# Part of a mixture layer's last batches placed among the next attention's units

### What does this kernel compute?

```python
x = x + tanh(g_ffn[1]) * L1_ffn(layernorm(x))      # stage 3: second mixture layer
x = x + tanh(g_xattn[2]) * L2_xattn(layernorm(x), ctx, mask)   # stage 4
...
def L1_ffn(h):                       # 16 experts, head dimension 64
    rw = gating(h, sim_matrix, gates)                 # [b, t, 16]
    q = einsum('bte,bted->btd', rw, einsum('btc,ecd->bted', h, q_proj))
    k = einsum('bte,bted->btd', rw, einsum('btc,ecd->bted', h, k_proj))
    v = einsum('bte,bted->btd', rw, einsum('btc,ecd->bted', h, v_proj))
    scores = where(causal, einsum('bqd,bkd->bqk', q, k) / 8, -inf)
    attn = einsum('bqk,bkd->bqd', softmax(scores), v)
    mixed = attn[:, :, None, :] * rw[..., None]
    return einsum('bted,edc->btc', mixed, o_proj)
```

### What was edited?

Batch 3's small attention and mix steps, batch 2's mix steps after its first, and the layer norms and queries of stage 4's batches 1 to 3 move from the 18 tail places into steps 0 to 12 of stage 4; the tail has 6 places. OWN3 gives ScalarE 35 of the 64 slots instead of 39, 4 or 5 (once 3) of each tile's 8. GpSimd no longer adds the query and key parts of the two sums: TensorE multiplies both with the identity and accumulates. ScalarE takes over the copy of the transposed gates from VectorE. Residuals 2 and 3 use other banks.

```diff
-        OWN3 = ["AADAAADA", "AADAAADA", "ADAADADA", "ADADADAD", "ADAADADA", "ADADADAD", "ADAADADA", "ADADADAD"]
+        OWN3 = ["ADADADAD", "ADAADADA", "ADADADAD", "ADAADADA", "DADADADD", "ADAADADA", "ADADADAD", "ADAADADA"]
...
-        SLOTS3, TAIL3 = NT * PAIRS3, 18
+        SLOTS3, TAIL3 = NT * PAIRS3, 6
...
-        LATE_T, LATE_Q = {2: [4, 5], 4: [5, 6]}, {2: [6, 7], 4: [7, 8]}
+        LATE_T, LATE_Q = {2: [4, 5], 4: [6, 11]}, {2: [6, 7], 4: [7, 12]}
...
-        BP3 = [37, 40, 43, 46, 53, 56, 59, 62, 67, 68, 70, 71, 76, 77, 78, 79]
-        MIX3 = [38, 41, 44, 47, 54, 57, 60, 63, 68, 69, 72, 74, 77, 78, 79, 80]
-        OUT3 = [41, 44, 47, 50, 57, 60, 63, 66, 69, 70, 71, 74, 78, 79, 80, 81]
+        BP3 = [37, 40, 43, 46, 53, 56, 59, 62, 67]
+        MIX3 = [38, 41, 44, 47, 54, 57, 60, 63, 68]
+        OUT3 = [41, 44, 47, 50, 57, 60, 63, 66]
...
-                d = sumD3[:, t % 2, :]
-                tt(qk3[:, t % 2, :], sumP3[:, 0:2 * D1], d[:, 0:2 * D1], ALU.add).then_inc(sig["qk_sum"], 1)
...
-                tr(bank(QKBANK3)[:, j * P:(j + 1) * P], qk3[:, j, :], ident).then_inc(sig["qkT_mm"], 1)
+                o = bank(QKBANK3)[:, j * P:(j + 1) * P]
+                mm(o, sumP3[:, t % 2, 0:2 * D1], ident, start=True, stop=False)
+                mm(o, sumD3[:, t % 2, 0:2 * D1], ident, start=False, stop=True).then_inc(sig["qkT_mm"], 1)
...
                 for i in range(STEPS24):
+                    if s == 4:
+                        remainder_first3(i)
...
+                    if s == 4:
+                        remainder3(i)
...
+            def remainder3(i):
+                if i == 0:
+                    spread_gates3(9)
+                    outputs3(8)
+                    spread_gates3(10)
+                if i == 1:
+                    outputs3(9)
+                    spread_gates3(11)
+                    outputs3(10)
+                    queries_keys_transpose3(NT - 1)
+                if i == 2:
+                    scores3(NT - 2)
+                    scores3(NT - 1)
+                    ln_T(4, 1)
+                if i == 4:
+                    probs_transpose3(NT - 2)
+                if i == 5:
+                    attend3(NT - 2)
+                    attend3(NT - 1)
+                if i == 6:
+                    spread_gates3(12)
+                if i == 7:
+                    spread_gates3(13)
+                if i == 8:
+                    spread_gates3(15)
+                if i == 9:
+                    outputs3(14)
+                    outputs3(15)
+            def remainder_first3(i):
+                if i == 2:
+                    outputs3(11)
+                if i == 3:
+                    queries(4, 1)
+                if i == 5:
+                    probs_transpose3(NT - 1)
+                if i == 8:
+                    spread_gates3(14)
+                    outputs3(12)
+                    outputs3(13)
...
+            def remainder3(i):
+                if i == 0:
+                    mix3(9)
+                    mix3(10)
+                    ln_norm(4, 1)
+                if i == 1:
+                    mix3(11)
+                if i == 2:
+                    residual(3, 2, o=obank3(2), ready=("mix_used", 3 * E1 // 4))
+                    masked3(NT - 2)
+                if i == 3:
+                    masked3(NT - 1)
+                    ln_norm(4, 2)
+                if i == 4:
+                    normalise3(NT - 2)
+                    normalise3(NT - 1)
+                if i in (6, 7, 8):
+                    mix3(6 + i)
+                if i == 9:
+                    residual(3, 3, o=obank3(3), ready=("mix_used", B * E1 // 4))
+                if i == 10:
+                    ln_norm(4, 3)
```

More of the change, by code:

```diff
@@ L153, in flamingo_blocks @@
         U = kvb[:].rearrange("p b n -> p (b n)")[:, 0:2 * T].rearrange("p (k n) -> p k n", k=2)
-        pair16 = sb("pair16", [P, E1 * D1], F32R)
+        pairF, pair16 = twice("pair16", [P, E1 * D1])
         simn = sb("sim_n", [P, E1])
@@ L199, in flamingo_blocks @@
         spread3 = w1hi[:, E1 * 3 * D1:E1 * 4 * D1]
-        mixT = PT
         flat = S[:].rearrange("p k n -> p (k n)")
@@ L205, in flamingo_blocks @@
         sumD3 = flat[:, zat:zat + 6 * D1].rearrange("p (k n) -> p k n", k=2)
-        sumP3 = flat[:, zat + 6 * D1:zat + 9 * D1]
-        qk3 = flat[:, zat + 9 * D1:zat + 13 * D1].rearrange("p (k n) -> p k n", k=2)
+        sumP3 = flat[:, zat + 6 * D1:zat + 12 * D1].rearrange("p (k n) -> p k n", k=2)
         qT3, at = carve(0, B, T)
@@ L215, in flamingo_blocks @@
         s3, at = carve(at, 4)
+        spare, at = carve(at, 2 * T)
+        mixL = [pairF[:, 0:2 * T], pairF[:, 2 * T:4 * T], spare]
         SL = E2 * CAP2
@@ L242, in flamingo_blocks @@
             r1_mm r1_exp sel_set pos_mm gg_set ggT_mm gT_set mA mG h1 hg hg_used acc_evac
-            ss_set ss_pw l3_mm l3_sub l3_exp g3_set h3_lo w3_hi w3_lo z_act_mm z_dve_mm z_dve z_act z_sum qk_sum v3_set qkT_mm qk_set
+            ss_set ss_pw l3_mm l3_sub l3_exp g3_set h3_lo w3_hi w3_lo z_act_mm z_dve_mm z_dve z_act z_sum g3T_hi v3_set qkT_mm qk_set
             s3_mm s3_sub s3_exp s3_inv s3_norm PT3_mm PT3_set a3_mm a3_set pair_set g3T_mm g3T_set bp_mm mix_set mix_used
@@ L296, in flamingo_blocks @@
                   "normal": (27, 28), "scaled": (28, 29), "PT": (30, 31), "PTout": (31, 32), "attend": (33, 33), "aT": (34,)}
-        LAST3 = {"qkT": (12, 20), "qk": (21,), "scores": (22, 22), "masked": (22, 23), "exp": (23, 24),
-                 "normal": (25, 25), "scaled": (25, 25), "PT": (25, 26), "PTout": (26, 27), "attend": (27, 27), "aT": (28,)}
-        BP3 = [37, 40, 43, 46, 53, 56, 59, 62, 67, 68, 70, 71, 76, 77, 78, 79]
-        MIX3 = [38, 41, 44, 47, 54, 57, 60, 63, 68, 69, 72, 74, 77, 78, 79, 80]
-        OUT3 = [41, 44, 47, 50, 57, 60, 63, 66, 69, 70, 71, 74, 78, 79, 80, 81]
-        RES4, RSQRT4, LN4, LNT4, LNO4, Q4, QO4 = [52, 67], [6, 7], [62, 74], [66, 74], [67, 75], [69, 77], [70, 78]
+        LAST3 = {"qkT": (12, 99)}
+        BP3 = [37, 40, 43, 46, 53, 56, 59, 62, 67]
+        MIX3 = [38, 41, 44, 47, 54, 57, 60, 63, 68]
+        OUT3 = [41, 44, 47, 50, 57, 60, 63, 66]
+        RES4, RSQRT4, LN4, LNT4, LNO4, Q4, QO4 = [52, 67], [6, 7], [60], [66], [67], [68], [69]
         GATES5 = 8
@@ L357, in turn_bank @@
                 return 3
-            if s == 4 and b < 2:
-                return 2 + b
+            if s == 4 and b in (0, 2):
+                return 2 - b // 2
             return {0: 6, 0.5: 4, 1: 6}.get(s, 0) + b % 2
@@ L365, in turns3 @@
             for b in range(B):
-                at = (TURNS3 if b < B - 1 else LAST3)[what]
+                at = (TURNS3 if b < B - 1 else LAST3).get(what, ())
                 found += [b if len(at) == 1 else 2 * b + j for j in range(len(at)) if n == 2 * b * PAIRS3 + at[j]]
@@ L391, in bpbank3, with mixed3 @@
         def bpbank3(v):
-            return BPBANK3[v % 2 if v >= 8 else 0]
+            return QKBANK3 if v >= 12 else BPBANK3[v % 2 if v >= 8 else 0]
+        def mixed3(v):
+            return PT[:, v % 4, :] if v < 8 else mixL[v % 3]
         def obank3(b):
-            return PS[:, OBANK3 if b < B - 1 else ABANK3, 0:2 * C]
+            return PS[:, OBANK3[b], 0:2 * C]
         def qbank(s, b):
-            return 2 + b if s == 4 and b < 2 else b % 2
+            return {0: 2, 2: 1}.get(b, b % 2) if s == 4 else b % 2
         def bank7(n):
@@ L470, in sums3 @@
             def sums3(t):
-                first, sums = scaled3(t), summed3(t)
+                first, sums, o = scaled3(t), summed3(t), sumP3[:, t % 2, :]
                 for k in range(2, scaled3(t + 1) - first):
@@ L477, in sums3 @@
                         pool.wait_ge(sig["z_sum"], sums + k - 2)
[L478 to L481, removed]
+                    elif t >= 2:
+                        pool.wait_ge(sig["v3_set"], t - 1)
+                        pool.wait_ge(sig["qkT_mm"], t - 1)
+                    a = Z3[:, (n - 1) % RING3, :] if k == 2 else o
+                    tt(o, a, Z3[:, n % RING3, :], ALU.add).then_inc(sig["z_sum"], 1)
                 pool.wait_ge(sig["z_sum"], summed3(t + 1))
                 pool.wait_ge(sig["z_dve"], added3(t + 1))
-                if t >= 2:
-                    pool.wait_ge(sig["qkT_mm"], t - 1)
-                d = sumD3[:, t % 2, :]
-                tt(qk3[:, t % 2, :], sumP3[:, 0:2 * D1], d[:, 0:2 * D1], ALU.add).then_inc(sig["qk_sum"], 1)
-                v = [x[:, 2 * D1:].unsqueeze(1).broadcast_to([P, 2, D1]) for x in (sumP3, d)]
+                v = [x[:, 2 * D1:].unsqueeze(1).broadcast_to([P, 2, D1]) for x in (o, sumD3[:, t % 2, :])]
                 tt(v3d[:, t // 2, t % 2, :].rearrange("p (k d) -> p k d", k=2), v[0], v[1], ALU.add)\
@@ L579, in _ @@
                     .then_inc(sig["sc_less"], 1)
-                if u in (1, 2):
-                    rsqrt(4, [u + 1])
+                if u in (2, 9):
+                    rsqrt(4, [2 + u // 9])
```

(87 more changed lines are left out.)

2 lines of the change are left out of this document (1 added, 1 removed).

### What did one profiled run look like?

The page is one execution under the profiler, slowest core; times in us unless marked ns, Lnnn a source line. Parts: engine busy times, 40 slices in busy tenths (PEclk is TensorE's granted clock), DMA queues, the critical chain, the costliest instruction groups (busy, mean ns, idle before and its releaser), DMA issues.

```text
span 491.3 us, 7211 instructions
## 1 busy us (share of the span) xinstructions
PE 421.2 (86%) x2354; PEld 320.2 (65%) x2354; DVE 318.3 (65%) x864; ACT 262.4 (53%) x586; POOL 241.5 (49%) x257
## 2 busy tenths in 40 slices
PE   3786998899999979987689997788788899698797
PEld 2675786578778835565567886544464698366696
DVE  4777646576988457887665675677746401899943
ACT  1566665756666638754555543155552585244341
POOL 1263889887787739933886550253410000244510
PEclk9997999999999998999889999999996999989899
DMA  8600000000000054000000000300400000000001
GB/s 347 277 1 0 1 1 1 1 0 2 0 0 2 0 182 162 1 2 0 0 3 0 2 0 3 117 1 1 171 2 0 1 1 1 0 2 0 1 1 44
DMA packets 2197, 16.37 MB, mean 33 GB/s; under 512 B 368, under 2 KB 1008, under 8 KB 1264
## 3 DMA queue, kind: packets, MB, share of 16 engines
q1 hardware_dynamic: 2160, 15.91, 8.4%
HBM read 15.39 MB, written 0.52 MB: 32 GB/s over the span
## 4 chain that ended last, share of the span: by engine, by line
PE 38%; POOL 26%; DVE 20%; issue 11%; ACT 3%; DMA 1%; POOLq 0%; ACTq 0%; DVEq 0%
POOL rounded_scores L535 9%; PE banks L919 4%; POOL pair L535 4%; POOL rounded_probsT L535 4%; POOL scores L481 4%; PE banks L1088 3%; DVE smax L1996 2%; PE banks L926 2%; PE banks L1280 2%; PE banks L1170 2%; PE banks L1178 2%; DVE ln_stats L1697 2%; DVE ln_h L1713 2%; PE banks L1247 1%; DVE in_first L1730 1%
## 5 line engine op out<-in xcount | busy, mean ns | idle before, releaser
L456 POOL TENSOR_TENSOR ln_rstd<-ln_var_eps,half_neg 128x2 f32<-128x2 f32 x32 | 22.6, 707 | 116.6 <-DVE ln_var_eps L1702 116.2
L1927 DVE TENSOR_TENSOR scores<-region,banks 128x512 f32<-128x512 f32 x64 | 43.7, 684 | 40.7 <-ACT region L1542 18.4
L1542 ACT ACTIVATE region<-banks 128x512 f32<-128x512 f32 x68 | 40.6, 599 | 35.3 <-PE banks L827 32.2
L1457 ACT ACTIVATE scores<-scores 128x512 f32<-128x512 f32 x48 | 30.3, 630 | 51.5 <-DVE scores L1997 27.1
L535 POOL TENSOR_TENSOR rounded_scores<-scores,rounded_probsT 128x512 fp32r<-128x512 f32 x32 | 42.5, 1329 | 9.8 <-ACT rounded_probsT L1549 9.7
L926 PEld LDWEIGHTS banks<-in_first,scores 128*128 128x128 f32 x192 | 24.4, 148 | 33.9 <-issue 15.8
L481 POOL TENSOR_TENSOR scores<-scores 128x192 f32<-128x192 f32 x62 | 37.1, 598 | 15.9 <-ACT scores L1598 8.8
L1598 ACT ACTIVATE scores<-banks,gates_tok 128x192 f32<-128x192 f32 x78 | 29.4, 421 | 26.8 <-PE banks L1005 16.8
L1730 DVE SCALAR_TENSOR_TENSOR in_first<-banks,tanh_gain,in_first 128x256 f32<-128x256 f32 x32 | 15.2, 476 | 39.5 <-PE banks L1201 29.2
L926 PE MATMUL banks<-in_first,scores 128*128 128x128 f32 x192 | 31.2, 288 | 9.1 <-ACT scores L1457 5.1
L577 POOL TENSOR_TENSOR scores<-scores,smax 128x512 f32<-128x512 f32 x16 | 16.8, 1048 | 36.3 <-DVE smax L1994 36.3
(11 more groups left out here) (307 smaller groups left out, 1181.0 us busy)
## 6 DMA issues: line engine op xcount, KB each, us to landing
in_moe0a<-p_moe0a SPq DMA_DIRECT2D x1, 2176.0 KB, 12.2
in_moe0b<-p_moe0b SPq DMA_DIRECT2D x1, 2176.0 KB, 16.9
w_high<-p_mixw SPq DMA_DIRECT2D x1, 2048.0 KB, 7.6
in_moe0b<-p_moe2b SPq DMA_DIRECT2D x1, 2048.0 KB, 8.8
in_moe0a<-p_moe2a SPq DMA_DIRECT2D x1, 2048.0 KB, 7.7
w_high<-p_gqa SPq DMA_DIRECT2D x1, 1408.0 KB, 5.9
in_first<-p_first SPq DMA_DIRECT2D x1, 1228.0 KB, 5.6
in_attn<-p_attn SPq DMA_DIRECT2D x1, 993.0 KB, 7.6
```

Source lines behind the costliest of these rows:

```text
L1457: A(S[:, i % 6, :], S[:, i % 6, :], ACT.Exp, scale=1.0 if s == 4 else SCALE[s])\
L1542: A(H1[:, i % 2, :], PS[:, 6 + i % 2, :], ACT.Gelu_apprx_tanh).then_inc(sig["h1"], 1)
L1927: tt(Hg[:, i % 2, :], H1[:, i % 2, :], PS[:, 4 + i % 2, :], ALU.mult).then_inc(sig["hg"], 1)
```

### How long did it take before?

| what | value |
|---|---|
| median time | 491.87 us |
| the profiled execution's own time | 493.11 us |
| its span | 491.3 us |
| TensorE busy | 421.2 us (86%) |
| VectorE busy | 318.3 us (65%) |
| ScalarE busy | 262.4 us (53%) |
| GpSimd busy | 241.5 us (49%) |
| chain that ended last | TensorE 38%, GpSimd 26%, VectorE 20%, issue 11%, ScalarE 3% |

### Did it help?

Change in run time: +1.3%.

The changed kernel took 498.85 us (median of 4 runs, 498.29 to 500.8) beside 492.06 us before it: ratio 1.0133, 95% interval 1.0111 to 1.0156, so it is slower by about 6.5 us.

The account below looks back on a forecast made before the run. The prediction took GpSimd to set the early pace, then VectorE and TensorE, with tail and first units waiting by turns: 491.9 - 4 (GpSimd relief) + 1.5 (TensorE closings) - 3 (overlap) = 486.4 us, range 481.5 to 491.

Parts of the forecast that it names:

- GpSimd's adds set the pace of the early projections: Early second mixture layer: eight adds (5.9 us) and three query-key closings (1.4 us) leave GpSimd; 4 us counted as gained.
- The two terms: Early projections: 4 us gained by relieving GpSimd, 1.5 us lost to fp32 closing sums on TensorE (0.3 us a tile).
- From the start of the tail to the twelfth unit 40 us instead of 43: Mixture tail and first units: TensorE's idle time takes in part of the moved work; 3 us gained.
- Nothing after the twelfth unit changes, so both gains reach the end: After the twelfth unit: no change, so the early and late gains both show in the total, 486.4 us.
- the early gain: Early second mixture layer: 4 us from GpSimd's relief, against 1.5 us lost to closings on TensorE.
- The way to slower that was named: First ten steps: hand-overs cost 0.9 us each and VectorE takes the early gain, 495 us; chance of slower 0.11.

Follow-up runs that it names:

- ownership alone: The kernel before with only the new OWN3 ownership of slots, GpSimd still closing each tile's sums: 490.34 us, ratio 0.9966.
- early part: The kernel before with new slot ownership, closing sums on TensorE and the gates' copy on ScalarE, batch 3's placement unchanged: 492.5 us, ratio 1.0015.

### Why was the prediction wrong?

The main cause of the 6.5 us lost is the placement of batch 3's part among the units. With everything else of the change (the new ownership of the slots, the closing sums on TensorE, the gates' copy on ScalarE) and the old placement the kernel took 492.5 us (1.0015 of the time before), with the move 498.85 us (1.0133). In the new order TensorE meets batch 3's dependent pieces before the other engines have finished them: it stood still for 2.20 and 1.19 us for the softmax, for 0.78 and 1.31 us for products, for 2.67 us for the norm. And behind such waits the clock that TensorE is granted (as a share of full speed) fell, to means of 0.64 to 0.78 in three stretches, where it had been 1.00.

From the last projection to the sixteenth unit's scores the profiled executions took 66.3 us instead of 56.6. TensorE's idle time grew by 2.9 us, and its busy time from 46.72 to 53.56 us, 6.8 us, for nearly the same number of matmul records (331 and 334). Matmuls with overwritten results put into those waits, 7.7 us of work, held the clock at 1.00; the other matmuls then took 48.4 us. So about 5.1 of the 6.8 us were the low clock, and the other 1.7 us are there at full clock too. That kernel took 495.24 us, 3.6 us less than the changed one (2.7 us by the ratios). With batch 3's softmax left out, about 1.5 us of TensorE's work, the kernel took 492.33 us.

Point by point:

- **GpSimd's adds set the pace of the early projections; eight of them and the closings go: right in mechanism.** The forecast counted 4 us gained less 1.5 us for the closings on TensorE, 2.5 us. The projections took 67.2 instead of 70.2 us, 3.0 us. The ownership alone does that (67.0 us, eight GpSimd instructions fewer, 5.4 us of its busy time). VectorE took over as the limit, as forecast. The two terms were off and made up for each other: the ownership brought about 3.2 us instead of 4, and the closings added 1.9 us of TensorE's busy time but only 0.2 us of length instead of 1.5. TensorE was not as full as its 14.95 of 19 us made it look, since its clock was 0.82 there; with the change it was 1.00. What that higher clock was worth in the projections no run shows.
- **From the start of the tail to the twelfth unit 40 us instead of 43, 3 us gained: this step failed.** From the last projection, which is about 4 us ahead of the start that the 43 us imply, it was 53.8 instead of 46.9 us, 6.9 us lost. The forecast added up work per engine and let the idle time of TensorE (2.56 of 4 us busy in the tail, 3.15 of 5 in the first units) take some of it in. It left out that the moved pieces form one chain through four engines, so that TensorE's idle time grew, from 9.85 to 12.77 us up to the sixteenth unit, and it took TensorE's clock for constant.
- **"Nothing after the twelfth unit changes, so both gains reach the end": failed too.** From the twelfth to the sixteenth unit it is 12.5 instead of 9.7 us, at a clock of 0.73. And the early gain did not reach the end in full: with the old placement the whole early part gives 1.0015 of the time before, the ownership alone 0.9966, about 1.7 us. In the traces of both, the part from the sixteenth unit on took 146.2 and 146.3 instead of 143.7 us, with a clock of 0.91 instead of 0.93 and 125.7 and 125.9 instead of 122.5 us of TensorE's busy time for the same 738 records. One fall of the clock stands behind a wait of 1.87 us that brought none in the kernel before (1.86 us). With that wait filled by two overwritten matmuls the kernel took 490.21 us, but its trace shows only 0.4 us gained in that part, so the clock is a likely reason and not a shown one.
- **The way to slower that was named** (each hand-over among the steps costs 0.9 us, and the early gain is lost: 495 us) had the wait half of the mechanism, and batch 3's norm, one step ahead of the thirteenth unit, was indeed the longest wait, 2.67 us. It had no term for the clock, about 5.1 of the 9.8 us by which the stretch grew.

The Trainium skill, TensorE: Matmul & The Clock Gate, section "A second HAM failure mode: psum-queue depth-cycling", tells of TensorE standing idle between groups of matmuls often enough for its clock to swing between half and full rate. The traces agree on the swing: the scores of one unit take 1.02 us or, behind a wait, 1.92 and 2.05 us. They don't tie it to how often TensorE waits: the kernel before stood idle for 9.85 us of this stretch too, never more than 1.6 us at a time, and kept a clock of 1.00.

What stays open: the waits called "issue" (1.47 and 0.73 us in the changed kernel, 0.90 and 2.00 us with the waits filled), for which the profile shows no cause; why a wait of 1.87 us is followed by the low clock in one kernel and one of 1.86 us not in another; and why the early part with the closings on TensorE (1.0015) is slower than the ownership alone (0.9966) when the traces of both agree in the projections, in the units and behind them within 0.2 us each.

### What carries over to other kernels?

Filling idle time of an in-order engine with pieces of a dependent chain moves the waits of that chain into the engine. Lay out when each piece's input is ready before adding up busy times; to put a piece a step or two later than that is the obvious next try, and no run here made it. For TensorE read the granted clock with the busy share: a busy share of 84% at 0.69 of the clock is in part waste that looks like work, and long waits can cost more behind them (here about 5.1 us of slower matmuls) than they add in idle time (2.9 us). And look whether an early gain reaches the end: here 3 us won in one stage showed as 1.7 us in one kernel and not at all in another.

### What was not expected of the hardware?

Adding 7.7 us of useless matmuls to a kernel in which TensorE is busy most of the time made it 3.6 us faster (2.7 us by the ratios), because the granted clock stayed at 1.00 where it had a mean of 0.90 over 66 us. Filling only the softmax waits, the first of them, took away the first drop and left the later ones, with no gain at the end (499.8 us).
